# Last self-attention: attention output computed already turned, probabilities divided and row sums taken on ScalarE

**Profiler page.** One profiled execution on the slowest core, in us unless ns is written; L12 is line 12 of the kernel. 1 busy time (PEld: TensorE's weight loads), 2 busy tenths in 40 slices (PEclk: granted clock), 3 DMA queues, 4 the chain that ended last, 5 costly groups with the idle time before them and its releaser, 6 DMA issues. The chain is left out here.

```text
span 2551.1 us, 103353 instructions
## 1 busy us (share of the span) xinstructions
PE 2381.0 (93%) x44640; PEld 1961.5 (77%) x44640; DVE 1817.8 (71%) x3828; ACT 1251.6 (49%) x2826; POOL 840.3 (33%) x741
## 2 busy tenths in 40 slices
PE   7999999999989939999996999999997999999997
PEld 6888888888855537888875777777776888888885
DVE  6778777778867872222226888888896788888886
ACT  5666666665545532333225777776763323233232
POOL 3233333333321213344335444444222232323231
PEclk9999999999989959999998999999998999999998
DMA  6455555554414271111116887887772000000000
GB/s 202 139 155 156 153 156 157 157 151 131 112 31 136 79 305 53 50 49 47 51 54 203 240 231 224 227 233 223 214 205 74 3 3 3 11 11 11 11 11 26
DMA packets 199682, 298.98 MB, mean 117 GB/s; under 512 B 29496, under 2 KB 107452, under 8 KB 197952
## 3 DMA queue, kind: packets, MB, share of 16 engines
q1 hardware_dynamic: 192416, 275.58, 36.6%
q0 software_dynamic: 6816, 16.79, 2.0%
HBM read 170.75 MB, written 78.77 MB: 98 GB/s over the span
## 5 line engine op out<-in xcount | busy, mean ns | idle before, releaser
L846 ACT ACTIVATE prob_x<-ps_score_x,neg_max_x 128x257 f32<-128x257 f32 x1024 | 402.6, 479 | 204.8 <-DVE neg_max_x L914 204.8
L914 DVE TENSOR_REDUCE neg_max_x<-ps_score_x 128x2 f32<-128x514 f32 x512 | 328.9, 684 | 103.4 <-PE ps_score_x L730 102.2
L741 PEld LDWEIGHTS ps_v_x<-v_wide_x,probT_x 128*32 128x32 f32 x18432 | 289.3, 109 | 125.4 <-issue 118.4
L741 PE MATMUL ps_v_x<-v_wide_x,probT_x 128*32 128x68 f32 x18432 | 337.0, 224 | 24.8 <-issue 17.9
L938 DVE STREAM_TRANSPOSE probT_x<-prob_x 128x1152 f32<-128x1152 f32 x256 | 344.1, 1344 | 0.1
L1080 POOL TENSOR_TENSOR ctxT_x_lo<-ready,ctxT_x_hi 128x514 fp32r<-128x514 f32 x128 | 153.0, 1195 | 368.7 <-ACT ctxT_x_hi L825 311.8
L2444 POOL TENSOR_TENSOR rot_s<-turned_s,swapped_s 128x512 f32<-128x512 f32 x128 | 164.3, 1295 | 326.9 <-DVE swapped_s L2373 283.9
L1080 POOL TENSOR_TENSOR split<-loaded,split 128x514 fp32r<-128x514 f32 x128 | 153.5, 1200 | 329.4 <-ACT split L825 314.8
L231 PE MATMUL ps_x<-split,w_q_x_hi 128*128 128x258 f32 x1024 | 208.8, 301 | 13.3 <-POOL split L1080 10.1
L1984 DVE TENSOR_TENSOR hid_moe<-ps_up_moe,silu_moe 128x512 f32<-128x512 f32 x71 | 49.1, 692 | 203.5 <-PE ps_up_moe L231 203.5
L730 PE MATMUL ps_score_x<-kT_x,q_x 32*64 32x257 f32 x4096 | 177.6, 402 | 12.6 <-ACT prob_x L846 9.1
(11 more groups left out here) (299 smaller groups left out, 5967.5 us busy)
## 6 DMA issues: line engine op xcount, KB each, us to landing
v_wide_x<-v_x SPq DMA_DIRECT2D x512, 76.5 KB, 2.2
v_out_x<-v_x SPq DMA_DIRECT2D x128, 306.0 KB, 4.0
v_wide_x<-v_out_x SPq DMA_DIRECT2D x512, 76.5 KB, 3.1
ready<-ctx SPq DMA_DIRECT2D x128, 257.0 KB, 3.6
loaded<-ctx SPq DMA_DIRECT2D x128, 257.0 KB, 4.1
gate_whole<-moe_experts SPq DMA_DIRECT2D x32, 256.0 KB, 3.9
lo_out<-gate_whole SPq DMA_DIRECT2D x32, 256.0 KB
w_moe<-lo_out SPq DMA_DIRECT2D x8, 1024.0 KB, 8.7
```

The costliest lines, as they stand in the source:

```text
L741: ins = pe.do.matmul(self.ps_v[r * T:(r + 1) * T, b % 2, :, :], self.probT[b % 3][:, r, n * T:(n + 1) * T], self.v_wide[b % 4][:, :, r, n, ...
L846: act.do.activation(self.prob[b % 3][:, r, 0:S], self.ps[:, r, 0:S], ACT.Exp, bias=self.neg_max[b % 2][:, r:r + 1]).then_inc(*s.exp.at(tag ...
L914: dve.do.tensor_reduce(self.neg_max[b % 2][:, r], self.ps[:, r, 0:S], AX_X, ALU.max, negate=True).then_inc(*s.neg_max.at(tag, b, half))
```

**Starting point.**

- time, median of 3 runs: 2555.43 us (2554.0 to 2556.09)
- the profiled execution: its time / its span: 2553.02 us / 2551.1 us
- TensorE busy over the span (mean granted clock): 93% (0.969)
- VectorE / ScalarE / GpSimd busy over the span: 71% / 49% / 33%
- the stage of the change, 2000 to 2500 us: TensorE / VectorE / ScalarE / GpSimd busy: 495.76 / 411.22 / 150.38 / 153.88 of 500 us

**Task.**

```python
def _L1_attn_ref(x, W_qkv, W_out):       # x: (128, 32, 256)
    qkv = jnp.einsum('bse,ef->bsf', x, W_qkv).reshape(batch, 32, 3, 16, 64)
    q, k, v = (qkv[:, :, 0], qkv[:, :, 1], qkv[:, :, 2])
    q = rotary_embedding(q, 32, 64)
    k = rotary_embedding(k, 32, 64)
    scores = jnp.einsum('bqhd,bkhd->bhqk', q, k) * 64 ** -0.5
    scores = jnp.where(mask, scores, NEG_INF)            # causal
    weights = jax.nn.softmax(scores, axis=-1)
    out = jnp.einsum('bhqk,bkhd->bqhd', weights, v).reshape(batch, 32, 1024)
    return jnp.einsum('bsf,fe->bse', out, W_out)
...
x = x + _L1_attn_ref(_layernorm(x), L1_attn_W_qkv, L1_attn_W_out)
x = x + _L1_ffn_ref(_layernorm(x), L1_ffn_weight)
```

**Change tried.** The scores and the weighed values now share four PSUM banks, each with the scores in its first half (only two of them) and the weighed values in its second. `weigh` has v as the stationary operand (32 by 64) and the transposed probabilities as the moving one (32 columns), so the result has the head dimension on the partitions and needs no `turn_out`. Since the row sums then lie on the wrong axis, the probabilities are divided before they are transposed: ScalarE's exponential takes the negated maximum as its bias and gives the row sums as an accumulated output, in 16 instructions of 128x32 (one a head) in place of one of 128x512, and VectorE's subtraction of the maximum and its sums fall away. The 128x1024 scaling out of PSUM becomes a 128x512 multiplication in SBUF. The weighing of group g-2 moves from the end of the step before to the middle of the step, behind the projections of q and k; scores move to the front of the step. VectorE masks first in the step, divides and transposes behind the low parts of the output, and does the adding of the output before the row work of the next layer, whose statistics come ahead of the layer norm's.

```diff
     def scores(self, pe, g, q_k):
-        s, tag, R = self.s, self.tag, self.order.R
+        s, R = self.s, self.order.R
         if g:
-            if self.bound is None:
-                pe.wait_ge(s.s_shift, tag, g - 1)
-            else:
-                pe.wait_ge(s.s_masked, g - 1)
+            pe.wait_ge(s.s_masked, g - 1)
         for heads, q, k in q_k(g):
             for b in range(BPG):
                 for r in range(R):
                     ins = pe.do.matmul(self.score[b * T:(b + 1) * T, r, heads, :], q(b, r), k(b, r), start=True, stop=True)
-        ins.then_inc(*s.s_score.at(tag, g))
+        ins.then_inc(*s.s_score.at("s1", g))
+
+    def mask(self, dve, g):
+        s, t, e = self.s, self.t, g % 2
+        dve.wait_ge(s.s_score, "s1", g)
+        if g >= 2:
+            dve.wait_ge(s.s_exp, "s1", g - 2)
+        for r in range(self.order.R):
+            ins = dve.do.scalar_tensor_tensor(out=self.cell(t["shifted"][e][:, :])[:, r], in0=self.score[:, r], scalar=self.scale,
+                                              in1=self.bound.unsqueeze(1).to_broadcast([P, self.order.NH, T]), op0=ALU.mult, op1=ALU.min)
+        ins.then_inc(*s.s_masked.at(g))
+        dve.wait_ge(s.s_masked, g)
+        dve.do.tensor_reduce(self.stat(t["neg_max"][e][:, :]), self.cell(t["shifted"][e][:, :]), AX_X, ALU.max, negate=True).then_inc(
+            *s.s_max.at("s1", g))
 
     def exponent(self, act, g):
-        s, tag, e = self.s, self.tag, g % 2
-        act.wait_ge(s.s_shift, tag, g)
-        act.do.activation(self.t["prob"][e][:, :], self.t["shifted"][e][:, :], ACT.Exp,
-                          scale=self.scale if self.bound is None else 1.0).then_inc(*s.s_exp.at(tag, g))
-
-    def softmax(self, dve, g):
-        s, tag, t, e = self.s, self.tag, self.t, g % 2
-        R, NH = self.order.R, self.order.NH
-        src = self.score
-        dve.wait_ge(s.s_score, tag, g)
+        s, t, e = self.s, self.t, g % 2
+        act.wait_ge(s.s_max, "s1", g)
         if g >= 2:
-            dve.wait_ge(s.s_exp, tag, g - 2)
-            dve.wait_ge(s.s_probT, tag, g - 2)
-            dve.wait_ge(s.s_out, tag, g - 2)
-        if self.bound is not None:
-            for r in range(R):
-                ins = dve.do.scalar_tensor_tensor(out=self.cell(t["shifted"][e][:, :])[:, r], in0=self.score[:, r], scalar=self.scale,
-                                                  in1=self.bound.unsqueeze(1).to_broadcast([P, NH, T]), op0=ALU.mult, op1=ALU.min)
-            ins.then_inc(*s.s_masked.at(g))
-            dve.wait_ge(s.s_masked, g)
-            src = self.cell(t["shifted"][e][:, :])
-        dve.do.tensor_reduce(self.stat(t["neg_max"][e][:, :]), src, AX_X, ALU.max, negate=True).then_inc(*s.s_max.at(tag, g))
-        dve.wait_ge(s.s_max, tag, g)
-        dve.do.tensor_tensor(self.cell(t["shifted"][e][:, :]), src,
-                             self.stat(t["neg_max"][e][:, :]).unsqueeze(3).to_broadcast([P, R, NH, T]), ALU.add).then_inc(
-            *s.s_shift.at(tag, g))
-        dve.wait_ge(s.s_exp, tag, g)
+            act.wait_ge(s.s_probT, "s1", g - 2)
+            act.wait_ge(s.s_inv, "s1", g - 2)
+        for n in range(H):
+            own = slice(n * T, (n + 1) * T)
+            ins = act.do.activation(t["prob"][e][:, own], t["shifted"][e][:, own], ACT.Exp, bias=t["neg_max"][e][:, n:n + 1],
+                                    accum_out=t["sums"][e][:, n:n + 1])
+        ins.then_inc(*s.s_exp.at("s1", g))
+
+    def divide(self, dve, g):
+        s, t, e = self.s, self.t, g % 2
+        by_head = lambda a: a.rearrange("p (h q) -> p h q", q=T)
+        dve.wait_ge(s.s_exp, "s1", g)
+        dve.do.reciprocal(t["inv"][e][:, :], t["sums"][e][:, :]).then_inc(*s.s_inv.at("s1", g))
+        dve.wait_ge(s.s_inv, "s1", g)
+        dve.do.tensor_tensor(by_head(t["prob"][e][:, :]), by_head(t["prob"][e][:, :]),
+                             t["inv"][e][:, :].unsqueeze(2).to_broadcast([P, H, T]), ALU.mult).then_inc(*s.s_even.at(g))
+        dve.wait_ge(s.s_even, g)
         if g >= 2:
-            dve.wait_ge(s.s_pv, tag, g - 2)
-        dve.do.transpose(t["probT"][e][:, :], t["prob"][e][:, :]).then_inc(*s.s_probT.at(tag, g))
-        dve.do.tensor_reduce(t["sums"][e][:, :], t["prob"][e][:, :].rearrange("p (h q) -> p h q", q=T), AX_X, ALU.add).then_inc(
-            *s.s_sum.at(tag, g))
-        dve.wait_ge(s.s_sum, tag, g)
-        own, sums = self.order.cells(t["inv"][e][:, :]), self.stat(t["sums"][e][:, :])
-        if len(own.shape) == 4:
-            sums = sums.rearrange("p r (m e) -> p r m e", m=own.shape[2])
-        dve.do.reciprocal(own, sums).then_inc(*s.s_inv.at(tag, g))
+            dve.wait_ge(s.s_pv, "s1", g - 2)
+        dve.do.transpose(t["probT"][e][:, :], t["prob"][e][:, :]).then_inc(*s.s_probT.at("s1", g))
 
     def weigh(self, pe, g, out, v, dv):
-        s, tag, probT = self.s, self.tag, self.t["probT"][g % 2]
-        pe.wait_ge(s.s_probT, tag, g)
-        for h in range(H):
-            c0 = self.order.column[h]
-            for b in range(BPG):
-                rows = slice(b * T, (b + 1) * T)
-                ins = pe.do.matmul(out[rows, h, :], probT[rows, c0:c0 + T], v[rows, h * dv:(h + 1) * dv], start=True, stop=True)
-        ins.then_inc(*s.s_pv.at(tag, g))
+        s, probT = self.s, self.t["probT"][g % 2]
+        pe.wait_ge(s.s_probT, "s1", g)
+        for n in range(H // 2):
+            for x in range(2):
+                h = 2 * n + x
+                c0 = self.order.column[h]
+                for b in range(BPG):
+                    rows = slice(b * T, (b + 1) * T)
+                    ins = pe.do.matmul(out[x * dv:(x + 1) * dv, b, n, :], v[rows, h * dv:(h + 1) * dv], probT[rows, c0:c0 + T],
+                                       start=True, stop=True)
+        ins.then_inc(*s.s_pv.at("s1", g))
...
-        ps_score = stack.enter_context(nc.psum_tensor(f"ps_score_{tag}", [P, R, 512], F32))
-        ps_out = stack.enter_context(nc.psum_tensor(f"ps_out_{tag}", [P, F1], F32))
+        order = HeadOrder(R, lambda r, n: n * R + r)
+        halves = stack.enter_context(nc.psum_tensor(f"ps_halves_{tag}", [P, BPG, 512], F32))
         self.banks = Ring([stack.enter_context(nc.psum_tensor(f"ps_{i}_{tag}", [P, 512], F32)) for i in range(4)])
-        self.out = ps_out[:, :].rearrange("p (h d) -> p h d", d=D1)
-        self.soft = SelfSoftmax(s, tag, order, self.t, ps_score[:, :, 0:order.NH * T].rearrange("p r (n q) -> p r n q", q=T),
+        self.out = halves[:, :, 256:512].rearrange("p b (n q) -> p b n q", q=T)
...
+    def out_part(self, c):
+
+        return self.out[:, 2 * c:2 * c + 2, :, :]
+
+    def attn_part(self, t, c):
+
+        return t[:, :].rearrange("p (n b q) -> p b n q", n=H // 2, q=T)[:, 2 * c:2 * c + 2, :, :]
...
-        def turn_out(g, c):
-            bank, emptied = banks.take(("attn", g, c), s.a_lo, g, c)
-            pe.wait_ge(s.s_out, tag, g)
-            if emptied:
-                pe.wait_ge(*emptied)
-            for n in range(4):
-                ins = pe.do.transpose(bank[:, n * P:(n + 1) * P], self.attn[:, c * 512 + n * P:c * 512 + (n + 1) * P], ident[:, :])
-            ins.then_inc(*s.a_T.at(g, c))
-
         def project_out(g):
             bank, emptied = banks.take(("o", g), s.s_x1, g)
-            pe.wait_ge(s.a_hi, g, self.NB - 1)
-            pe.wait_ge(s.a_lo, g, self.NB - 1)
+            pe.wait_ge(s.a_hi, g, 0)
+            pe.wait_ge(s.a_lo, g, 0)
...
             if g == 2:
                 self.bit.sum_weight(pe)
+            if before:
+                pe.wait_ge(s.r_qkT, g - 1, 1, self.NB - 1)
+                if g >= 3:
+                    pe.wait_ge(s.a_lo, g - 3, 0)
+                self.soft.scores(pe, g - 1, q_k)
             if now:
                 project(g, 0, 0)
                 project(g, 0, 1)
-            if out:
-                turn_out(g - 2, 0)
-            if now:
                 project(g, 1, 0)
                 project(g, 1, 1)
             if out:
-                turn_out(g - 2, 1)
+                pe.wait_ge(s.s_v, tag, g - 2, self.NB - 1)
+                if before:
+                    pe.wait_ge(s.s_masked, g - 1)
+                self.soft.weigh(pe, g - 2, self.out, self.v[g % 2], D1)
             if now:
+                project(g, 2, 0)
                 turn(g, 0, 0)
                 turn(g, 0, 1)
-            if before:
-                pe.wait_ge(s.r_qkT, g - 1, 1, self.NB - 1)
-                self.soft.scores(pe, g - 1, q_k)
-            if now:
-                project(g, 2, 0)
-                turn(g, 1, 0)
             if out:
                 project_out(g - 2)
+            if now:
+                turn(g, 1, 0)
             if n < SG and j == 3:
                 for k in range(KD):
                     self.ln.turn(pe, n, k, banks)
             if now:
                 turn(g, 1, 1)
-                project(g, 2, 1)
             if 0 <= last < G:
                 self.bit.turn(pe, last)
-            if before:
```

(67 more changed lines are left out.)

**After the run.** Run time went down by 1.3%.

The changed kernel takes 2522.12 us (median; 2515.89 to 2527.18) where the kernel before takes 2555.76: a ratio of 0.9866, 95% interval 0.9847 to 0.9885. A second measurement of the same kernel, taken beside later experiments, gave 2530.63 us against 2557.11, ratio 0.9888 (0.9868 to 0.9909). So it is 1.1 to 1.3% faster, 26 to 34 us. (The row sums are taken on ScalarE; the division of the probabilities is VectorE's.)

The account below looks back on a forecast made before the run. TensorE, busy 495.8 of 500 us, was taken to set the pace; 0.86 us from turns plus 0.7 from weighing, 1.56 us times 32 groups, gave 50 us: 2555 - 50 + 10 = 2515 us, range 2500 to 2543.

Parts of the forecast that it names:

- the output turns: TensorE, each group: two output turns of four transposes, 0.43 us each, fall away; 0.86 us saved.
- The saving by the weighing: TensorE, each group: 128 weighing instructions priced like the scores, 1.3 us in place of 1.99 us; 0.7 us saved.
- the exponentials are hidden: ScalarE, each step: sixteen exponentials, 4.8 us, end before TensorE reaches the output projection at an estimated 10.3 us.
- the 0.3 us estimated: ScalarE: price of one 128x32 exponential with bias and accumulated sum, 4.8 us for sixteen.
- the amount that can be hidden: ScalarE, each step: up to 5.3 us of exponentials fit before TensorE's output projection would wait.
- The deduction of 10 us: Whole stage: steps with masks late from VectorE's row work lose perhaps 1 us each; with longer fill and drain, 10 us.
- VectorE's saved work is worth nothing by itself: Stage of the change: VectorE has 89 of 500 us to spare, so its work that falls away gains nothing.
- The strongest way to the other side: Exponentials of 0.46 us, 7.4 us for sixteen; TensorE waits 2.1 us in 32 steps, about 2582 us; slower by over 0.2%: 0.13.

**Why the prediction was right, and what was off in it.**

In this section the "stage" is the last part of the kernel, from the load of the output weights on, and a "step" is the time from the scores of one group of 128 rows to those of the next; there are 32 groups. A "quiet" step has no periodic row work. In one step of four, the "layer-norm step", TensorE also turns rows for the layer norm.

The prediction was 2515 us in a range of 2500 to 2543, by this sum: 0.86 us of TensorE's time saved by the output turns, 0.7 us by the weighing, times 32 groups 50 us, less 10 us for steps with late masks and for fill and drain. Measured were 2522.1 and 2530.6 us, 26 to 34 us less than before; the stage itself is 30 to 33 us shorter.

**The main cause is TensorE's work.** TensorE was busy 99.2% of the stage before, and its list lost eight transposes and a quarter of the weighing's time (1.92 to 1.42 us) in each of 32 groups: the quiet step fell from 17.70 to 16.42 us. With eight transposes a step put back alone, the step was 17.32 us and the kernel 2552.2 us, 0.25% under before. So the turns are between three fifths of the gain (0.78 of the 1.28 us of a quiet step) and four fifths (by the two times), and the weighing is the rest. No run has the weighing or the new order of the lists put back alone; that the distances of the turns and of the weighing add up to the whole 1.28 us leaves nothing for the order in a quiet step.

**The saving by the weighing was sized too large.** I took its new price from the scores, whose stationary tile is 64x32 where this one is 32x64. It takes 1.42 us of TensorE where it took 1.92 us: 0.50 us saved, not 0.7, which is 6 us in all. With 32 instead of 64 columns of v stationary, and the same number of instructions, it takes 1.22 us like the scores; with the instructions in another order it stays at 1.42 us. So it is the 64 columns of the tile, not its area (its load takes 131 ns, against 104 ns with 32 columns; that the load is what counts is not shown). The turns were sized 0.08 us too large (0.35 and 0.43 us apart, not twice 0.43). With 1.28 us in place of 1.56 us a group, the work saved is 41 us and not 50.

**That the exponentials are hidden was right in the quiet steps and wrong in the step behind a layer-norm step.** Sixteen pairs of an exponential (308 ns) and a read of its sum (188 ns) stand 0.305 us apart, close to the 0.3 us estimated, 4.9 us in all. With one 128x512 exponential in their place the quiet step stayed at 16.41 us. I had put the amount that can be hidden at 5.3 us; with four pairs (1.22 us) more, 0.35 us of them reached TensorE, so it is about 5.75 us in a quiet step. Behind a layer-norm step there is no room, as the whole 1.22 us arrived. The Trainium skill, ScalarE: Activation LUTs, section What ACT_TABLE_LOAD costs, gives 280 ns and 0.833 ns an element for an activation with a pointer bias, which is 307 ns here. The trace agrees (308 ns in the mean).

**The deduction of 10 us came out at 8 to 11 us (41 less 30 to 33).** Its two parts can be read from the profiles. The first is at the ends: from the stage's start to the first scores it took 25.9 us before and 17.4 and 18.6 us after, since the scores now stand at the front of a step, but from the last scores but one to the end 51.0 us before and 60.6 and 61.1 us after. Together the ends are 1 to 3 us longer, where two groups' saving would have made them 2.6 us shorter. The second is in the steps: the 30 between save 33 to 34 us, and 38 us if all had saved as much as quiet ones.

There the waits were found at more places than I named. The layer-norm step is 18.03 us where a quiet one and eight transposes make 17.3: the ring of four PSUM banks hands the last projection of v the bank that VectorE is still emptying. With the turn of the quantised rows moved ahead of it, that step fell to 17.29 us. The step behind it is 16.84 us, since VectorE's row work makes the mask late, then ScalarE's exponentials, the low part and the output projection; with 1.8 us of row work moved out of the way it fell to 16.44 us. Together these two cost about 0.7 and 0.4 us, less the 0.3 us that the layer-norm step already cost before.

**That VectorE's saved work is worth nothing by itself was right in quiet steps only.** There TensorE never waits for VectorE. With the subtraction and the row sums given back to VectorE (1.3 us a step), the step behind a layer-norm step grew from 16.84 to 17.27 us, though ScalarE had 4 us less to do. VectorE's saving is also smaller than the diff suggests, as the division takes 1.58 us in the mean; with GpSimd's additions out of its way (four buffers for their results in place of two) it took 0.73 us, and no step changed.

The strongest way to the other side, exponentials of 0.46 us each and 2.1 us of wait a step, did not come, since the read of the sum overlaps the next exponential.

**What to carry to other kernels.**

Where an engine is busy 99% of a stage, price its list instruction by instruction by start-to-start distances, not by durations, and take the distance from a row with the same shape, not only the same area. Then look at the steps that carry periodic work. A wait taken out of one of them comes back in the next until the other engine's work has been spread too. Here the layer-norm step and the one behind it, 18.03 and 16.84 us, became 17.29 and 17.76 with TensorE's turn moved alone. With VectorE's row work spread as well (and four buffers for GpSimd) they were 17.30 and 16.44 us and the kernel took 2514.0 us. When stages run one after the other, compare the stage and not only the total: here the unchanged stages moved the total by more than 13 us between profiles.

**What the runs showed of the hardware that was not expected.**

- **A VectorE multiplication of two SBUF tiles more than doubles beside GpSimd.** The 128x512 division by the row sums took 1.82 us in most steps with GpSimd's 128x512 additions running and 0.69 us in most without, and GpSimd's two additions took 2.99 us together instead of 2.66 us. The Trainium skill, SBUF — State Buffer, section Who interferes with whom, says that a VectorE instruction with two SBUF inputs contends with a GpSimd instruction that reads SBUF. The trace agrees: VectorE's operations that read one input from PSUM kept their 0.69 us.
- **The accumulated sum is an instruction of its own.** The read of one sum is 188 ns long and overlaps its neighbours; exponential and read together are 0.305 us apart.
- **The width of a small stationary tile has a price.** Loads of 32x64, 64x32 and 32x32 tiles took 131, 106 and 104 ns, and 128 instructions with them, each with 32 moving columns, 1.42, 1.22 and 1.22 us.
- **The stages ahead are not steady.** Profiles began the last stage between 1934.2 and 1947.7 us with the same work ahead of it. Why is open.
